# PSUM evacuation of transposed x chunks: alternate ScalarE and VectorE by chunk, in place of first half on ScalarE, second half on VectorE

### What is the reference?

```python
def attn(x, w_qkv, w_o):                       # 16 heads of 64
    q, k, v = split(x @ w_qkv)
    scores = einsum('...hqd,...hkd->...hqk', q, k) / sqrt(1024)
    attn = softmax(where(causal, scores, -1e30))
    return einsum('...hqk,...hkd->...qhd', attn, v).reshape(..., 1024) @ w_o

def ffn(x, rms_w, gate_w, W1, b1, W2, b2):     # 8 experts, 1024 -> 4096 -> 1024
    xn = x * rsqrt(mean(x * x) + 1e-6) * rms_w
    scores = softmax(xn @ gate_w.T)
    e = argmax(scores)
    return (silu(xn @ W1[e] + b1[e]) @ W2[e] + b2[e]) * max(scores)

xn = layernorm(x)
out = x + attn(xn, w_qkv, w_o) + ffn(xn, rms_w, gate_w, W1, b1, W2, b2)
```

### What was edited?

Chunk s of x is evacuated by ScalarE where s is even and by VectorE where it is odd, in all 16 groups. Before, chunks 0 to 31 went through ScalarE and 32 to 63 through VectorE. The waits of the store and of the projections follow: they now name both engines' semaphores. The number of copies by each engine stays 32.

```diff
-NXA = 32
@@ class Plan
-        self.act_out = {("X", 0, s_) for s_ in range(NXA)}
+
+        self.act_out = {("X", 0, s_) for s_ in range(0, 4 * NG, 2)}
@@ SyncE, store of a group
                             for s_ in range(4 * g, 4 * g + 4):
-                                w.wait_ge(s_xev if s_ < NXA else s_pjev, P.nth[("X", 0, s_)])
+                                w.wait_ge(s_pjev if s_ % 2 else s_xev, P.nth[("X", 0, s_)])
@@ TensorE, group_ready
                     if n_ < NG:
-                        w.wait_ge(s_xev if 4 * n_ + 3 < NXA else s_pjev, P.nth[("X", 0, 4 * n_ + 3)])
+                        w.wait_ge(s_xev, P.nth[("X", 0, 4 * n_ + 2)])
+                        w.wait_ge(s_pjev, P.nth[("X", 0, 4 * n_ + 3)])
```

### Where does the old version spend its time?

One profiled execution on the slowest core, in us unless ns is written; L12 is line 12 of the kernel. 1 busy time (PEld: TensorE's weight loads), 2 busy tenths in 40 slices (PEclk: granted clock), 3 DMA queues, 4 the chain that ended last, 5 costly groups with the idle time before them and its releaser, 6 DMA issues. The chain is left out here.

```text
span 2628.0 us, 66629 instructions; the slowest of 8 cores (2566.8 to 2628.0 us)
## 1 busy us (share of the span) xinstructions
PE 2185.3 (83%) x26536; PEld 1452.0 (55%) x26536; DVE 697.8 (27%) x1769; ACT 1460.5 (56%) x1989; POOL 257.4 (10%) x284
## 2 busy tenths in 40 slices
PE   2778888888998989999999887888679678669997
PEld 2555655555665556666666544655446355447753
DVE  3446624445544224233233211200000000000005
ACT  2455787666776778888888898332223132223320
POOL 0000000000000110000000000222122122112311
PEclk9789999999999999999999999899899898889999
DMA  6445486787766997677666260378894898890229
GB/s 167 161 146 167 150 178 154 171 220 186 188 159 158 216 209 177 154 163 194 165 172 165 102 156 11 82 201 196 208 232 123 180 245 203 202 194 28 65 69 333
DMA packets 82706, 436.82 MB, mean 166 GB/s; under 512 B 25440, under 2 KB 26192, under 8 KB 57704
## 3 DMA queue, kind: packets, MB, share of 16 engines
q0 software_dynamic: 34672, 222.75, 41.1%
q1 hardware_dynamic: 47736, 209.80, 24.2%
HBM read 900.91 MB, written 118.75 MB: 388 GB/s over the span
## 5 line engine op out<-in xcount | busy, mean ns | idle before, releaser
L630 ACT ACTIVATE apt<-pss 128x1024 bf16<-128x1024 f32 (+1 forms) x1120 | 1096.8, 1010 | 320.6 <-PE pss L507 269.0
L1057 ACT ACTIVATE mhs<-mph,mb 128x128 bf16<-128x128 f32 x736 | 250.9, 367 | 641.5 <-PE mph L989 613.3
L989 PE MATMUL mph<-mxt,pool 128*128 128x128 bf16 x5888 | 353.5, 221 | 27.3 <-DMA pool<-w1qb,mwi 15.8
L989 PEld LDWEIGHTS mph<-mxt,pool 128*128 128x128 bf16 x5888 | 341.5, 99 | 48.8 <-issue 34.7
L560 PE MATMUL psj<-pool 128*128 128x128 bf16 x4096 | 318.5, 228 | 47.4 <-ACT pool L651 22.9
L552 PE MATMUL psj<-pool 128*128 128x512 bf16 x1024 | 303.6, 396 | 32.9 <-ACT pool L651 10.0
L560 PEld LDWEIGHTS psj<-pool 128*128 128x128 bf16 x4096 | 246.5, 102 | 134.3 <-issue 133.3
L1007 PE MATMUL mpy<-mw,mhs 128*128 128x512 bf16 x736 | 194.3, 429 | 95.1 <-DMA mw<-w2q,mwi 95.1
L526 PE MATMUL pso<-avp,apt 128*128 128x65 bf16 x4352 | 231.2, 195 | 25.3 <-issue 17.7
L526 PEld LDWEIGHTS pso<-avp,apt 128*128 128x128 bf16 x4352 | 191.1, 99 | 101.2 <-issue 62.9
L526 PE MATMUL pso<-pool,apt 128*128 128x65 bf16 x4352 | 228.8, 194 | 18.6 <-issue 15.2
(11 more groups left out here) (123 smaller groups left out, 1422.0 us busy)
## 6 DMA issues: line engine op xcount, KB each, us to landing
pool<-xnt_sp SPq DMA_DIRECT2D x96, 1024.0 KB, 8.0
w1qb<-w1q POOLq DMA_DIRECT2D x32, 2048.0 KB, 18.8
pool<-x_str SPq DMA_DIRECT2D x96, 512.0 KB, 4.5
xnt_sp<-pool SPq DMA_DIRECT2D x16, 1024.0 KB, 6.2
ysort_sp<-pool SPq DMA_DIRECT2D x23, 512.0 KB
out<-pool SPq DMA_DIRECT2D x16, 512.0 KB, 12.8
pool<-wp POOLq DMA_DIRECT2D x8, 768.0 KB, 14.2
xsort_sp<-OT SPq DMA_DIRECT2D x23, 256.0 KB, 11.4
```

The lines of the kernel that those rows point to most:

```text
L630: s.activation(PT[u % NPT][:].rearrange("p (h q) -> p h q", h=2)[:, :, 0:n], ps_s[u % 2][:].rearrange("p (h q) -> p h q", h=2)[:, :, 0:n], ...
L989: ins = t.matmul(ps_h[nh % 4][:, 0:128], w1s[q][:, dc * 1024 + ffc * 128:dc * 1024 + ffc * 128 + 128], xsT[b % 2][:, dc * 128:(dc + 1) * 128],
L1057: s.activation(hsl[q][:, ffc * 128:(ffc + 1) * 128], ps_h[nh % 4][:, 0:128], AF.Silu, bias=b1blk[b % 2][:, q * 8 + ffc:q * 8 + ffc + 1]).t ...
```

### What were the times without the change?

| what | value |
|---|---|
| time, median of 3 runs (lowest to highest) | 2698.55 us (2637.47 to 2712.02) |
| time of the profiled execution | 2629.51 us |
| its span, slowest core | 2628.0 us |
| spans of the 8 cores | 2566.8 to 2628.0 us |
| busy share of the span: PE, ACT, DVE | 83%, 56%, 27% |
| PE, ACT, DVE busy in 100 to 150 us (of 50 us) | 36.89, 26.40, 20.94 us, granted clock 0.76 |
| PE, ACT, DVE busy in 200 to 250 us (of 50 us) | 39.65, 29.88, 30.81 us, granted clock 0.93 |
| PE, ACT, DVE busy in 300 to 350 us (of 50 us) | 47.03, 39.13, 21.96 us, granted clock 1.00 |
| copies of x chunks by ACT (L651) | 32, first and last start 41.6 and 187.6 us |
| copies of x chunks by DVE (L705) | 32, first and last start 192.6 and 340.0 us |

### What was predicted before the run?

The change was taken to act in the first 345 us, where no engine is full and TensorE stands at handovers. Terms 0 - 2 + 7 gave about 5 us more on 2698.55 us; predicted 2702 us, range 2636 to 2722.

### Did it help?

The edit cost 0.74% of the run time.

The changed kernel is slower. Its time over the time before is 1.0074, 95% interval 1.0041 to 1.0107; on the median before of these runs, 2644.26 us, that is 19.6 us (10.8 to 28.3). In some executions of either kernel the cores of one die show a lower granted clock and the time is some per cent longer; every ratio here leaves them out. The profiled execution took 2656.91 us, against 2629.51 us before.

The account below looks back on a forecast made before the run.

Parts of the forecast that it names:

- The early wait stays where it is, because chunk 2 is even: Early half: the third chunk's copy stays on ScalarE behind the inverse deviations, so V's 2.71 us wait stays.
- Early half: about zero, 1 us either way: Early groups, chunks 1 and 3 moved to VectorE: about zero over eight groups, 1 us at most either way.
- Chunk 2 in the late half: 0.85 us each, 7 us: Late chunk 2 on ScalarE, behind the deviations and with a slower copy: 0.85 us more each, 7 us over eight groups.
- Chunk 0 in the late half: gains 2 us: Late chunk 0 on ScalarE no longer queues behind statistics: a gain of perhaps 2 us in all.
- 16 us more load on ScalarE: nothing charged: Late half: 16 copies add 16 us to ScalarE between exps; scores wait only 3.8 us for exps, so nothing charged.
- 69 us, if all 16 late copies stall V for 2.71 us at the slow rate: Strongest way to slower, late half: full V stalls and slow matmuls add 69 us, or 2768 us; over 2% slower: 0.04.

### Why was the prediction wrong?

In the first phase 16 groups of 4 chunks of x are normalised, turned, copied out of PSUM and projected; early half is here groups 0 to 7, late half groups 8 to 15, and the times of halves are means over the cores of one profiled execution. The main cause: in the late half the change hands the third chunk of each group (chunk 2) to ScalarE, whose queue holds, ahead of that copy, a wait for VectorE's layer-norm statistics, the inverse deviations computed from them, and often an exp. TensorE's next V projection takes the PSUM bank that this copy empties, so it waits for it at once. With chunk 2 alone moved, this half took 16.6 us longer (169.5 to 186.1 us); with the deviations moved behind the copy in the otherwise unchanged new kernel, 16.8 us of the loss went away (192.4 to 175.6 us). The whole change costs 22.9 us there and gains 6.3 us in the early half; the measured time is 0.74% longer (0.41% to 1.07%), about 19.6 us, where the sum of the prediction had 5 us. That the median of the changed kernel, 2668.32 us, lies within the predicted 2636 to 2722 us says nothing for that sum: the range was as wide as the spread of the runs before. (5 us on 2698.55 us is also 2704 us and not the 2702 us given.)

**"The early wait stays where it is, because chunk 2 is even": right.** V still waits 2.71 us for it in the early half, then runs 32 matmuls in 3.57 us.

**"Early half: about zero, 1 us either way": wrong, too small.** It gained 6.3 us, and 7.1 us with the early half alone changed, though the whole time of that kernel did not fall (1.0032 of before, 0.9991 to 1.0073). The copy of chunk 3 by VectorE ends 1.12 in place of 1.45 us after its last transpose starts, in the mean over the cores: 0.33 us, 8 groups, 2.6 us. I had 0.09 us for it, from one place. In the mean over the cores TensorE's idle time in that half fell by 3.7 us (52.6 to 48.9 us) and its busy time by 2.6 us (100.3 to 97.7 us). The second part goes with a higher clock: over 60 to 170 us the granted clock was 0.77 to 0.88 on the eight cores before and 0.84 to 0.90 after. What raised it there wasn't isolated. The copy of chunk 1, for which I had 0.2 us, ended 0.57 us later (3.00 against 2.43 us), but the transposes behind it waited only 0.3 us in all for VectorE's copies on core 0.

**"Chunk 2 in the late half: 0.85 us each, 7 us": the right mechanism, mis-sized, and the main miss.** It measured 16.6 us, in two parts. First, the delay: the copy ended 3.61 us after its transposes in place of 2.17 us, so 1.44 us each, 11.5 us for eight. I had counted the deviations (0.30 and 0.20 us) and the slower copy, 0.85 us in all, but not the exp of 1.02 us that ScalarE does between the transposes and the copy in seven of the eight groups (there the copy ended 3.73 us after them, in the group without an exp 2.73 us), although the program gives exp the first place in each slot. V's wait on core 0 grew by the same amount, 15.1 to 26.7 us. Second, the clock: about 5 us remain, and TensorE's busy time in that half grew by 4.5 us (143.6 to 148.1 us). Over the late half of core 0 the whole change adds 22.5 us, of which 7.8 us is TensorE being busy for longer with the same 1894 matmuls (144.63 to 152.39 us), at a granted clock of 0.92 in place of 0.97. I charged idle time and nothing for what follows it, though the row that I quoted showed the slow level: in the kernel before, 32 V matmuls took 3.57 us behind the 2.71 us wait, at a granted clock of 0.50, and 1.95 us behind a wait of 0.22 us, at 1.00:

```profile
109.50 1.95 PE L560 MATMUL psj<-pool 128*128 128x128 bf16 x32 [0.22 <-ACT pool L651]
```

The Trainium skill, "TensorE: Matmul & The Clock Gate", Part 1, gives the clock gate two levels, 1.2 and 2.4 GHz. The trace agrees, with the granted clocks of 0.50 and 1.00 over these two groups of matmuls.

**"Chunk 0 in the late half: gains 2 us": wrong sign.** Chunk 0 cost 5.8 us: with chunks 0 and 2 moved to ScalarE in the late half alone this half took 191.9 us, with chunk 2 alone 186.1 us. I took it that leaving VectorE's queue of statistics was all that counted; but ScalarE was normalising the next chunk or doing an exp when the transposes ended. In the mean its copy ended 0.54 us later (2.40 against 1.86 us after the last transpose starts); in group 13, for example, V waited 1.68 us for it on ScalarE and 0.47 us on VectorE.

**"16 us more load on ScalarE: nothing charged": right.** With the odd chunks on ScalarE in the late half, the same number of copies, that half took only 4.8 us longer; V's wait on core 0 was 15.3 us as before, K's wait for copies of x rose from 5.3 to 9.6 us, and scores waited 1.0 us for exps.

**"69 us, if all 16 late copies stall V for 2.71 us at the slow rate"** didn't come about: V waited 30.4 us in the late half of core 0, in 15 waits of 2.0 us each in the mean, and its matmuls took 246 ns in the mean against 229.

The sum had 0 - 2 + 7 = 5 us; the halves gave -6.3 + 5.8 + 16.6 = 16.1 us (16.6 us with the whole change). The step that failed is the price of a place in ScalarE's queue: it was read as the length of the operations that belong to the copy, not as all that the queue must finish first, and the clock that TensorE loses behind the waits was left out. For chunk 2 this made 7 us of what measured 16.6 us, for chunk 0 a gain of 2 us of what measured a loss of 5.8 us.

### What carries over to other kernels?

When a PSUM copy changes engine, list what stands ahead of it in that engine's program order, and give most weight to an instruction that waits for a third engine: here taking that wait and the deviations out of the copy's way gave back 16.8 of 22.9 us, while the same added load on other chunks cost 4.8 us. A copy that TensorE waits for at once should stand ahead of work that is needed only later; moving the deviations behind it made the kernel before 1.3% faster (0.2% to 2.3%). In the profiled first phase that is 36.7 us less, where the two ways of sharing out the copies differ by 16.6 us. The Trainium skill, "TensorEngine Tiling (Array Packing)", section "PSUM Bottleneck", says to use both ScalarE and VectorE for PSUM evacuation. Both kernels do; with the same 16 late copies on ScalarE, the late half was 4.8 us longer where they were the odd chunks and 22.4 us longer where they were the even ones.

### What did the runs show of the hardware that I had not expected?

The clock that goes with short waits can cost more than half as much as the waits. With the deviations moved behind the copy in the kernel before, the early half became 35.0 us shorter in the mean over six cores (151.6 to 116.6 us). TensorE's idle time in it fell by 20.6 us (52.2 to 31.6 us; on core 0 some 7 us of it in one wait of the first group) and its busy time by 14.4 us (99.4 to 85.0 us), of which under 1 us is an estimate for matmuls missing from the traces; the granted clock rose from 0.87 to 0.99. On core 0 before, V's 14 waits behind ScalarE's copies were at most 3.0 us long each. The same on core 0, from the normalisation of chunk 4 to that of chunk 32 (columns as length; PE, PEld, DVE, ACT, POOL; granted clock; DMA share; GB/s), first the kernel before, then with the deviations moved:

```profile
43.70:178.00 134.30, 93.28 (x954) 67.53 (x954) 60.87 (x149) 70.57 (x81) 0.00 (x0) 0.89 0.50 165
```

```profile
40.70:144.70 104.00, 77.79 (x941) 57.79 (x954) 61.63 (x151) 71.08 (x80) 0.00 (x0) 1.00 0.70 213
```

This stretch became 30.3 us shorter. V's wait for ScalarE's copies fell by 18.0 us (23.5 to 5.5 us), while K's rose by 5.2 us (8.3 to 13.5 us). The granted clock rose from 0.89 to 1.00, V's matmuls went from 249 to 219 ns in the mean, and TensorE's busy time fell by 15.5 us, of which some 5 us are 13 K matmuls of 0.39 us missing from the second trace: about 10 of the 30 us are left for the clock.
